# Attention with unnormalised probabilities, low halves on GpSimd, and an output that DMA transposes

## What was changed

The probabilities stay unnormalised: the exponential gets a bias of log 256 less the scaled row maximum, and its output is split as it is. The row maxima are plain reductions with one scaling for all four, and the exponentials wait for all of them. ScalarE makes the high halves in two parts in place of four, GpSimd the low halves in two parts, and two DMA transposes take the place of four. The product with V has P transposed as its stationary side and V as its moving side, so that bank 5 holds queries on partitions. VectorE normalises it on eviction into `ao_n`, ScalarE and GpSimd split this into `ao_hl`, and DMA transposes that into `aoT`, which `att_back` reads. The order of work on each engine is rewritten around that.

```diff
@@ -106,7 +106,7 @@
 def ao_at(it, h):
-    return (h - 2) * L if h >= 2 else (2 + h) * L + (it % 2) * 2 * L
+    return (h - 2) * 2 * L if h >= 2 else (2 + h) * 2 * L + (it % 2) * 4 * L
 def k_at(it):
@@ -165,9 +165,10 @@
             NP = NT * (NT + 1) // 2 * P
             p_e = tmp("p_e", 2 * NP)
             p_hl = tmp("p_hl", 4 * NP, f16)
-            pT = tmp("pT", 2 * 2 * NT * L, f16)
-            ao_h, ao_l = tmp("ao_h", (GH + 2) * L, f16), tmp("ao_l", (GH + 2) * L, f16)
-            sneg, ssum, sinv = tmp("sneg", 8), tmp("ssum", 8), tmp("sinv", 8)
+            pT = tmp("pT", 4 * NP, f16)
+            ao_n, ao_hl = tmp("ao_n", 2 * L), tmp("ao_hl", 4 * L, f16)
+            aoT = tmp("aoT", (GH + 2) * 2 * L, f16)
+            smax, sneg, ssum, sinv = tmp("smax", 8), tmp("sneg", 8), tmp("ssum", 8), tmp("sinv", GH * NT)
         stage_ctx = ExitStack()
         with stage_ctx:
@@ -234,6 +236,7 @@
         HGRN_BANKS, FFN_BANKS, ATT_BANKS, MIX_BANKS = (0, 1, 2, 3), (4, 5, 0, 1), (6, 7, 6, 7), (0, 1, 5, 3)
         Q_OFF = [sum(range(t + 1)) * P for t in range(NT)]
         S_TILES = ((2, ((3, 0),)), (3, ((2, 0), (0, 3 * P))), (4, ((1, 0),)))
+        P_PARTS = ((Q_OFF[3], NP), (0, Q_OFF[3]))
         @block.sync
@@ -280,14 +283,19 @@
             def flip_p(G):
                 need(eng, pv_ready, G - 1)
-                for qb in reversed(range(NT)):
-                    n = (qb + 1) * P
-                    eng.wait_ge(p_lo, 4 * G + NT - qb)
-                    at = (G % 2) * 2 * NP + 2 * Q_OFF[qb]
-                    to = (G % 2) * 2 * NT * L
-                    eng.dma_start_transpose(
-                        pT[:, to:to + 2 * NT * L].rearrange("p (j q) -> p j q", q=L)[:, 0:2 * (qb + 1), qb * P:(qb + 1) * P],
-                        p_hl[:, at:at + 2 * n]).then_inc(pT_in[G % 2], 16)
+                for part, (lo, hi) in enumerate(P_PARTS):
+                    eng.wait_ge(p_lo, 2 * G + part + 1)
+                    at, n = (G % 2) * 2 * NP + 2 * lo, 2 * (hi - lo)
+                    eng.dma_start_transpose(pT[:, at:at + n].rearrange("p (j q) -> p j q", q=P),
+                                            p_hl[:, at:at + n]).then_inc(pT_in[G % 2], 16)
+
+            def flip_ao(it, h):
+
+                need(eng, out_ready, X_ATT + NT * (it if h >= 2 else it - 1))
+                eng.wait_ge(ao_lo, GH * it + h + 1)
+                at, to = (h % 2) * 2 * L, ao_at(it, h)
+                eng.dma_start_transpose(aoT[:, to:to + 2 * L].rearrange("p (j q) -> p j q", q=P),
+                                        ao_hl[:, at:at + 2 * L]).then_inc(ao_in[h % 2], 16)
             def flip_y(n, b, blocks):
@@ -303,13 +311,21 @@
                 flip_p(GH * it)
                 if it < NKV * B - 1:
                     later_chunk(it + FIRST_ATT_CHUNK + 5, CH_ATT)
+                if it:
+                    flip_ao(it - 1, 2)
                 if ln:
                     flip_y(*ln, (0, 1))
                 flip_p(GH * it + 1)
+                if it:
+                    flip_ao(it - 1, 3)
                 if ln:
                     flip_y(*ln, (2, 3))
                 flip_p(GH * it + 2)
+                flip_ao(it, 0)
                 flip_p(GH * it + 3)
+                flip_ao(it, 1)
+            flip_ao(NKV * B - 1, 2)
+            flip_ao(NKV * B - 1, 3)
             eng.wait_ge(x_new, X_MIX)
             eng.dma_start(bias[:, :], bias_in).then_inc(late_in, 16)
@@ -467,20 +483,22 @@
             def weigh_v(it, h):
                 G, v0 = GH * it + h, (it % 2) * L
-                pe.wait_ge(pT_in[h % 2], 128 * it + 64 * (h // 2) + 64)
-                need(pe, ao_lo, G)
-                for kb in range(NT):
-                    o = (h % 2) * 2 * NT * L + 2 * kb * L
-                    i = mm3(bank[5][:, kb * P:L], cols(v_h, v0 + kb * P, P), cols(v_l, v0 + kb * P, P),
-                            pT[:, o + kb * P:o + L], pT[:, o + L + kb * P:o + 2 * L], kb == 0, kb == NT - 1)
+                pe.wait_ge(pT_in[h % 2], 64 * it + 32 * (h // 2) + 32)
+                need(pe, ao_full, G)
+                for qb in reversed(range(NT)):
+                    for kb in range(qb + 1):
+                        o = (h % 2) * 2 * NP + 2 * Q_OFF[qb] + 2 * kb * P
+                        i = mm3(bank[5][:, qb * P:(qb + 1) * P], pT[:, o:o + P], pT[:, o + P:o + 2 * P],
+                                cols(v_h, v0 + kb * P, P), cols(v_l, v0 + kb * P, P), kb == 0, kb == qb)
                 i.then_inc(pv_ready, 1)
             def att_back(it, t):
                 if t == 0:
-                    pe.wait_ge(ao_lo, GH * (it + 1))
+                    pe.wait_ge(ao_in[0], 32 * (it + 1))
+                    pe.wait_ge(ao_in[1], 32 * (it + 1))
                 pe.wait_ge(x_new, X_ATT + NT * it + t - 1)
-                back(ATT_BANKS[t], t, ao_h, ao_l, slot(it // B + NQ + 1) + W_AO, (0, 1, 2, 3), True, True,
+                back(ATT_BANKS[t], t, aoT[:, :], aoT[:, L:], slot(it // B + NQ + 1) + W_AO, (0, 1, 2, 3), True, True,
                      lambda c: ao_at(it, c)).then_inc(out_ready, 1)
             def values(it):
@@ -528,8 +546,6 @@
                     pe.wait_ge(v_lo, it + 1)
                     key(it + 1, 1)
                 scores(it, 2)
-                if prev:
-                    att_back(it - 1, 0)
                 pe.wait_ge(v_lo, it + 1)
                 weigh_v(it, 0)
                 if following:
@@ -541,6 +557,7 @@
                     pe.wait_ge(rp_read, T + 2)
                     mix_base(0, 0)
                 if prev:
+                    att_back(it - 1, 0)
                     att_back(it - 1, 1)
                 scores(it, 3)
                 if prev:
@@ -565,11 +582,10 @@
             def att_end(ln):
                 last = NKV * B - 1
                 weigh_v(last, 2)
+                weigh_v(last, 3)
                 mix_begin()
                 pe.wait_ge(x_new, X_MIX - NT)
-                transpose_ln(ln, (0,))
-                weigh_v(last, 3)
-                transpose_ln(ln, (1,))
+                transpose_ln(ln)
                 yT_there(ln)
                 for t in range(NT):
                     att_back(last, t)
@@ -761,29 +777,29 @@
             def exps(G, h):
                 e = (h % 2) * NP
                 o = (h % 2) * NT
-                n_done = 0
+                act.wait_ge(s_neg, G + 1)
+                need(act, p_lo, 2 * G - 2)
+                need(act, s_inv, G - 1)
                 for bk, parts in S_TILES:
-                    n_done += len(parts)
                     for qb, at in parts:
                         n = (qb + 1) * P
-                        act.wait_ge(s_neg, 4 * G + n_done)
                         nc.scalar.activation(p_e[:, e + Q_OFF[qb]:e + Q_OFF[qb] + n], bank[bk][:, at:at + n], ACT.Exp,
-                                             scale=-1.0, bias=sneg[:, o + qb:o + qb + 1],
+                                             scale=SCORE, bias=sneg[:, o + qb:o + qb + 1],
                                              accum_out=ssum[:, o + qb:o + qb + 1]).then_inc(s_exp, 1)
             def probs_hi(it, h):
-                act.wait_ge(s_inv, GH * it + h + 1)
-                need(act, pT_in[h % 2], 128 * it + 64 * (h // 2))
                 e = (h % 2) * NP
-                for qb in reversed(range(NT)):
-                    n, at = (qb + 1) * P, 2 * (e + Q_OFF[qb])
-                    nc.scalar.activation(p_hl[:, at:at + 2 * n].rearrange("p (k s c) -> p k s c", s=2, c=P)[:, :, 0, :],
-                                         p_e[:, e + Q_OFF[qb]:e + Q_OFF[qb] + n].rearrange("p (k c) -> p k c", c=P), ACT.Copy,
-                                         scale=sinv[:, (h % 2) * NT + qb:(h % 2) * NT + qb + 1]).then_inc(p_hi, 1)
+                need(act, pT_in[h % 2], 64 * it + 32 * (h // 2))
+                for (lo, hi), exped in zip(P_PARTS, (1, 4)):
+                    act.wait_ge(s_exp, 4 * (GH * it + h) + exped)
+                    nc.scalar.activation(p_hl[:, 2 * (e + lo):2 * (e + hi)].rearrange("p (k s c) -> p k s c", s=2, c=P)[:, :, 0, :],
+                                         p_e[:, e + lo:e + hi].rearrange("p (k c) -> p k c", c=P), ACT.Copy).then_inc(p_hi, 1)
             def ao_part(it, h):
-                act.wait_ge(pv_ready, GH * it + h + 1)
-                nc.scalar.activation(cols(ao_h, ao_at(it, h), L), bank[5][:, :], ACT.Copy, scale=S_A / (S_P * S_Q)).then_inc(ao_hi, 1)
+                act.wait_ge(ao_full, GH * it + h + 1)
+                need(act, ao_in[h % 2], 32 * it + 16 * (h // 2))
+                nc.scalar.activation(ao_hl[:, (h % 2) * 2 * L:(h % 2) * 2 * L + L], ao_n[:, (h % 2) * L:(h % 2 + 1) * L],
+                                     ACT.Copy).then_inc(ao_hi, 1)
             def next_chunk(it):
@@ -794,35 +810,34 @@
                 G, T = GH * it, 5 * it + 3
                 exps(G, 0)
-                rope_hi(T, 0, q_h[:, 2 * L:3 * L])
+                probs_hi(it, 0)
                 if prev:
```

(151 more changed lines are left out.)

## The program it belongs to

```python
xqkv = x @ Wqkv                      # x: layer-normed, 4 x 512 x 512
xq, xk = rope(xq), rope(xk)          # 16 query heads, 4 key heads of 128
xk, xv = repeat(xk, 4), repeat(xv, 4)
scores = einsum('bqhd,bkhd->bhqk', xq, xk) * HEAD_DIM ** -0.5 + causal_add
probs = softmax(scores, axis=-1)
attn = einsum('bhqk,bkhd->bqhd', probs, xv).reshape(B, S, q_size)
x = x + attn @ Wo
```

## Baseline

| | before |
|---|---|
| median of 3 runs | 1611.26 us (1609.22 to 1611.35) |
| profiled execution, time and span | 1611.53 us, span 1609.7 us |
| TensorE busy | 1463.5 us, 91% |
| VectorE busy | 976.9 us, 61% |
| ScalarE busy | 607.3 us, 38% |
| GpSimd busy | 276.8 us, 17% |
| 1350 to 1450 us: TensorE, VectorE busy, of 100 us | 83.60, 76.89 |
| 1450 to 1550 us: TensorE, VectorE busy, of 100 us | 71.52, 74.04 |

### One profiled run, no edit

The page is one execution under the profiler, slowest core; times in us unless marked ns, Lnnn a source line. Parts: engine busy times, 40 slices in busy tenths (PEclk is TensorE's granted clock), DMA queues, the critical chain, the costliest instruction groups (busy, mean ns, idle before and its releaser), DMA issues.

```text
span 1609.7 us, 26555 instructions
## 1 busy us (share of the span) xinstructions
PE 1463.5 (91%) x8320; PEld 739.5 (46%) x8320; DVE 976.9 (61%) x2037; ACT 607.3 (38%) x1300; POOL 276.8 (17%) x230
## 2 busy tenths in 40 slices
PE   6899999999999999997799989899999989888678
PEld 3444444444444444544445445454554545444334
DVE  5778763333333334556777677676776776777663
ACT  4454441211221122224544554545445545445200
POOL 1122210000000000003222222222223222221230
PEclk9999999999999999999899999999999999989879
DMA  6100010000010010002444333333233332334002
GB/s 225 40 1 20 20 40 20 25 34 20 20 39 20 20 33 17 16 17 50 81 67 76 81 71 76 65 77 60 62 78 81 68 78 65 75 66 92 7 27 78
DMA packets 196603, 84.83 MB, mean 53 GB/s; under 512 B 186704, under 2 KB 186704, under 8 KB 196560
## 3 DMA queue, kind: packets, MB, share of 16 engines
q1 hardware_dynamic: 196560, 84.29, 22.2%
HBM read 34.97 MB, written 4.19 MB: 24 GB/s over the span
## 4 chain that ended last, share of the span: by engine, by line
PE 48%; DVE 23%; issue 11%; ACT 9%; POOL 6%; DVEq 1%; ACTq 1%; DMA 0%; SPq 0%; POOLq 0%
PE bank L327 16%; PE bank L329 16%; PE bank L328 15%; POOL r_cos L1328 5%; DVE bank L1089 4%; DVE p_hl L1105 4%; DVE r_sin L1080 3%; ACT p_e L770 3%; DVE r_sin L1079 3%; DVE r_cos L1078 3%; ACT p_hl L780 2%; ACT w_h L664 1%; PE bank L358 1%; DVE ao_l L1112 1%; DVE y_l L931 1%
## 5 line engine op out<-in xcount | busy, mean ns | idle before, releaser
L327 PE MATMUL bank<-yT_h,w_h 128*128 (+1 forms) x1040 | 399.4, 384 | 27.7 <-DVE w_l L1135 15.9
L328 PE MATMUL bank<-yT_l,w_h 128*128 (+1 forms) x1040 | 398.9, 384 | 0.0
L329 PE MATMUL bank<-yT_h,w_l 128*128 (+1 forms) x1040 | 398.3, 383 | 0.0
L1328 POOL TENSOR_TENSOR r_cos<-r_cos,r_sin 128x512 f32<-128x512 f32 x80 | 101.3, 1266 | 495.4 <-DVE r_sin L1080 495.4
L327 PEld LDWEIGHTS bank<-yT_h,w_h 128*128 (+1 forms) x1040 | 102.6, 99 | 153.1 <-issue 32.4
L1048 DVE SCALAR_TENSOR_TENSOR gated<-bank,silu_g 128x512 f32<-128x512 f32 x64 | 44.2, 691 | 209.0 <-PE bank L329 208.7
L770 ACT ACTIVATE p_e<-bank,sneg 128x512 f32<-128x512 f32 (+3 forms) x256 | 131.8, 523 | 89.0 <-DVE bank L1089 89.0
L329 PEld LDWEIGHTS bank<-yT_h,w_l 128*128 (+1 forms) x1040 | 102.8, 99 | 123.6 <-issue 5.4
L759 ACT ACTIVATE w_h<-r_cos 128x512 f16<-128x512 f32 (+1 forms) x80 | 50.4, 629 | 280.7 <-POOL r_cos L1328 280.7
L328 PEld LDWEIGHTS bank<-yT_l,w_h 128*128 (+1 forms) x1040 | 102.6, 99 | 112.3 <-issue 4.0
L737 ACT ACTIVATE silu_g<-bank 128x512 f32<-128x512 f32 x64 | 38.1, 595 | 295.3 <-PE bank L329 295.3
(11 more groups left out here) (122 smaller groups left out, 2614.0 us busy)
## 6 DMA issues: line engine op xcount, KB each, us to landing
stage<-w_in SPq DMA_DIRECT2D x21, 768.0 KB, 4.3
stage<-w_in SPq DMA_DIRECT2D x20, 640.0 KB, 4.2
pT<-p_hl SPq DMA_TRANSPOSE x256, 2.8
out<-x SPq DMA_DIRECT2D x4, 1024.0 KB, 4.3
x<-x_in SPq DMA_DIRECT2D x3, 1024.0 KB, 8.4
x<-x_in SPq DMA_DIRECT2D x4, 256.0 KB, 3.4
rope_c<-rope_in SPq DMA_DIRECT2D x1, 256.0 KB, 9.9
rope_s<-rope_in SPq DMA_DIRECT2D x1, 256.0 KB, 9.4
```

Of the source, the lines that this page charges most:

```text
L327: nc.tensor.matmul(dst, ah, bh, start=first, stop=False)
L328: nc.tensor.matmul(dst, ah, bl, start=False, stop=False)
L329: return nc.tensor.matmul(dst, al, bh, start=False, stop=last)
L1328: nc.gpsimd.tensor_tensor(r_cos[:, s], r_cos[:, s], r_sin[:, s], ALU.add).then_inc(rp_sum, 1)
```

## On the chip

The edit saved 5.4% of the run time.

The changed kernel takes 1522.88 us (median of 4 runs, 1520.45 to 1526.8) against 1610.62 us for the kernel before, measured beside it: a ratio of 0.9459, 95% interval 0.9437 to 0.948.

A forecast was written before the change was run, and what follows sets the result against it. The prediction took TensorE, with short waits mainly on VectorE's low halves, to bound attention. About 2.9 us less a step over 15 steps (44 us), plus 3, less 2, gave -45 us: 1566 us, range 1538 to 1600.

The forecast's parts named there:

- TensorE's matmuls set the floor: Attention steps: a step's matmuls at the spacing seen take about 40 us, against 45.5 us a step.
- up to 5.5 us a step could go: Attention steps of 45.5 us: the most that could go above about 40 us of TensorE matmuls.
- VectorE, freed of the low halves of P: VectorE in attention: loses four low halves of 0.55 us a head and four accumulator reads of 0.138 us.
- the low half of V no longer queued behind them: VectorE's queue: V's low half, named for 11.2 us of TensorE's waits, no longer stands behind P's low halves.
- the later output blocks: TensorE in attention: output blocks start later, so the extra output transposes of 2.8 us each are off the path.
- 2.9 us less a step: Attention steps: about 2.9 us less each over 15 steps, 44 us.
- 3 us more at the end of attention: Last two attention steps, where VectorE is busiest: perhaps 3 us more gained.
- the longer way of the last output: Last attention output: its longer way takes back 2 us of the gain.
- The product with V transposed costs nothing: TensorE's product with V: 30 matmuls of 128 columns take 1.65 us against 1.63 for 12 wider ones, no price.
- 28.5 us a step on GpSimd: GpSimd in attention: rises from about 12 to 28.5 us a step, with 2.9 a head for P and 1.16 for output.
- the exponentials behind all four maxima: ScalarE's exponentials: wait about 1.5 us longer, with some 7 us of TensorE work between score sets.
- 2.8 us a transpose: Extra transposes of the attention output: 2.8 us each, off the path while the output blocks start later.

## Looking back

### Why the prediction was wrong: the direction held, the size and its reason did not

**Main cause.** The kernel became 88 us faster because work was put in another order in the engines' queues, above all on ScalarE. With nothing changed in the kernel before but three orders (ScalarE's high halves of the rotated queries and keys, in short the rotary halves, behind those of the probabilities and the attention output; the next chunk of weights split earlier; TensorE's first output block later) it took 1519.12 us against 1611.08, a ratio of 0.9426, where the full change has 0.9459. Of the three, the rotary halves alone gave 1538.19 us, 72 us; the weight chunk alone 1569.01 us; the output block alone 1625.72 us, which is slower.

This is how it works. ScalarE's queue in the kernel before (start, length, operation, and in brackets the idle time before it and who ended it):

```profile
1116.48 0.63 ACT L759 ACTIVATE w_h<-r_cos 128x512 f16<-128x512 f32 x1 [2.19 <-POOL r_cos L1328]
1117.02 0.58 ACT L786 ACTIVATE ao_h<-bank 128x512 f16<-128x512 f32 x1
```

and then VectorE and TensorE in the same stretch:

```profile
1117.63 0.69 DVE L1112 SCALAR_TENSOR_TENSOR ao_l<-bank,ao_h 128x512 f16<-128x512 f32 x1 [2.11 <-ACT ao_h L786]
1118.24 1.94 DVE L1105 SCALAR_TENSOR_TENSOR p_hl<-p_e,sinv,p_hl 128x512 f16<-128x512 f32 x4
1120.13 0.69 DVE L1135 SCALAR_TENSOR_TENSOR w_l<-bank,w_h 128x512 f32 x1
```

```profile
1118.38 0.39 PE L327 MATMUL bank<-pT,w_h 128*128 128x512 f16 x1 [0.37 <-DVE ao_l L1112]
1121.32 0.39 PE L327 MATMUL bank<-yT_h,w_h 128*128 x1 [1.14 <-DVE w_l L1135]
```

The product with V that `ao_h` reads was finished at about 1109, but ScalarE stood idle for 2.19 us, because the rotary half ahead of it in the queue waited for GpSimd's sum. GpSimd in turn had waited for VectorE's rotary products, which ended at 1115.10. VectorE then idled 2.11 us for `ao_h`, and its low halves of P and of V came later by as much, up to the waits of TensorE. Its longest, on the attention output ahead of the first output block, comes once a step:

```profile
1128.27 0.39 PE L327 MATMUL bank<-w_h,ao_h 128*128 x1 [2.33 <-DVE ao_l L1112]
```

The weight chunk stood behind a rotary half in the same way. ScalarE idled 4.27 us for GpSimd's sum, and VectorE then idled 3.87 us for the chunk's high half (L664):

```profile
1106.77 0.63 ACT L759 ACTIVATE w_h<-r_cos 128x512 f16<-128x512 f32 x1 [4.27 <-POOL r_cos L1328]
1107.35 1.27 ACT L664 ACTIVATE w_h<-stage  x1
```

So VectorE, GpSimd and ScalarE waited for one another in turn, and that set the pace more than any one engine's work. In these rows ScalarE starts nothing out of order; by the Trainium skill, "Perfetto Trace Analysis", section "Tensor Engine Instruction (MATMUL, LD_WEIGHTS)", ScalarE, VectorE and GpSimd take their instructions strictly in order, and the trace agrees. With the rotary half behind, the same line in the kernel with that order alone has no idle time before it:

```profile
1035.25 0.60 ACT L786 ACTIVATE ao_h<-bank 128x512 f16<-128x512 f32 x1
```

**What bounds the kernel.** The forecast said that TensorE's matmuls set the floor, at about 40 us a step of attention, and that up to 5.5 us a step could go. The floor held: the step went from 46.07 to 41.20 us, TensorE is busy for 411.04 of 412.00 us there, and with the orders alone the step is 40.27 us. The room was 6.1 us, since a step was 46.07 us long and not the 45.5 that counting eleven steps in 500 us had given. But TensorE's work did not set the pace before. Over the ten loop steps no wait of VectorE or ScalarE names it. And of two neighbouring steps the second has a faster output block and 1.4 us less of TensorE work, and it is as long as the first:

```profile
1028.00:1074.10 46.10, 42.27 (x270) 22.93 (x268) 33.40 (x83) 22.77 (x59) 12.12 (x10) 0.96 0.34 71
1074.10:1120.10 46.00, 40.89 (x269) 22.47 (x268) 33.30 (x82) 22.78 (x59) 12.12 (x10) 1.00 0.34 71
```

(Start:end, length, busy us of TensorE, of its weight loads, of VectorE, ScalarE and GpSimd, then TensorE's clock, the DMA share and GB/s.)

**Where the gain comes from.** The forecast gave it to VectorE, freed of the low halves of P, with the low half of V no longer queued behind them. That step failed. VectorE was not short of time but idle 12.7 of 46.07 us, and moving the low halves to GpSimd alone (the factor 1/sum left out of them) gave 1589.7 us, 21 us. With the low halves put back on VectorE the changed kernel took 1522.45 us, the same as 1522.88. The forecast read "TensorE waits for VectorE's `ao_l`" as too much work on VectorE; the next link, VectorE waiting for ScalarE (42.2 us in ten steps) and ScalarE for GpSimd (172.4 us in 50 waits), was in the same trace. Of the new orders it used only the later output blocks, as cover for the longer way of the output, though the diff had the others too.

**The size.** The forecast counted 2.9 us less a step, 44 us over 15 steps, and 3 us more at the end of attention. Measured were 4.87 us a step in the loop, and more outside it: 14.0 us in the first two steps and 19.6 us in the last three of attention. That is 82 us where 47 were counted. Taking all of the slack that it had found, 5.5 us over 15 steps, would also have given 82 us, in part by luck, since the room was 6.1 us a step and the transposed product took some of it back. It took about half, with no row that said why the rest should stay. The 2 us that it set against this, for the longer way of the last output, came out as 0.2 us (157.7 us behind the last low half of V against 157.5). The first and last steps have layer-norm work on ScalarE and VectorE, and TensorE's clock, granted at 0.91 and 0.94 there, rose to 0.96 and 1.00.

**The product with V transposed costs nothing.** So the forecast said, from the pace of short matmuls. By itself that is true: the 30 matmuls start over 1.67 us against 1.63 for the 12. But the step is 0.93 us longer than with the orders alone. The V projection behind the product, 48 matmuls of 128 columns, takes 3.67 us in a loop step, where it takes 2.68 us behind the 12 wide ones. In the changed kernel it runs at the usual pace at first and then in groups of three, 0.24 us from group to group where 0.17 is usual:

```profile
1029.41 0.22 PE L343 MATMUL bank<-w_h,yT_h 128*128 x1
...
1029.65 0.23 PE L343 MATMUL bank<-w_h,yT_h 128*128 x1
...
1029.89 0.23 PE L343 MATMUL bank<-w_h,yT_h 128*128 x1
```

The profile counts this as busy. The same 30 and 48 matmuls also stand in two steps that the program writes out outside TensorE's loop, and there the V projection takes 2.68 us; in the 13 steps of the loop it takes 3.62 to 3.73. What differs is the register instructions of TensorE's own sequencer, which work out the addresses in the loop. These are the first matmuls of each of the 16 groups of three, in a loop step with the register instructions beside them and then in a step outside the loop, where there are none (least, median and longest ns; first and last start):

```profile
L343 PE MATMUL bank<-w_h,yT_h x16: 219/227/228, 1028.9 to 1032.3; 128*128 x16
L343 PEldq FUSED_REGOPS  x13: 46/46/55, 1029.2 to 1032.2; - x13
```

```profile
L343 PE MATMUL bank<-w_h,yT_h x16: 219/219/219, 775.0 to 777.5; 128*128 128x128 f16 x16
```

So 78 short matmuls in a row are not slow as such. Behind the 12 wide ones the same loop code keeps the pace. The transposed product is thus not free in a loop, by about 1 us a step. That it is the register instructions is read from these rows; no run left them out.

**GpSimd and the exponentials.** The forecast's 28.5 us a step on GpSimd (its terms, 12 and four times 2.9 and 1.16, add up to 28.2) came out as 27.5, and neither this nor the exponentials behind all four maxima made TensorE wait in the loop. The later output, forecast at 2.8 us a transpose, lands in 3.4 us at the median and is hidden, but only because the first output block stands later: with the old orders in the changed kernel TensorE's first output block waited up to 11.1 us for it and the kernel took 1724.88 us. So the later block is a cost in the kernel before, where moving it alone took 16 us more, and seems to be a need in the changed one. That the latter is due to this order and not to the other two that were put back with it is read from the wait, not shown by a run with it alone.

**What the rest of the change is worth.** Unnormalised P, the transposed product and GpSimd's part together, on top of the orders: 0.9459 [0.9437, 0.948] against 0.9426 [0.941, 0.9441], nothing gained and perhaps 4 us lost. The slower V projection takes 9 us more in ten loop steps; the first two steps, 81.9 us against 86.4, give about half of it back.

### What to carry to other kernels

Where the bounding engine waits for an engine that is itself half idle, follow the wait on until it ends at an operation that stands behind another one's wait; moving one kind of operation back in that queue gave 72 us here, while moving 7 us of work a step off the engine named gave 21 us. Of a change that both moves work and rewrites orders, try the orders alone first. Check an order again whenever the way of a value gets longer: moving the first output block later cost 16 us in the one kernel and seems to be needed in the other.

### What the runs showed of the hardware

A wait of TensorE can cost more than it lasts. In the changed kernel with the old orders, the wait of 11 us and the block behind it (start:end, length, busy us of TensorE, of its weight loads, of VectorE, ScalarE and GpSimd, then TensorE's clock, the DMA share and GB/s):

```profile
1012.30:1025.20 12.90, 1.92 (x17) 1.12 (x16) 5.43 (x12) 6.87 (x19) 9.51 (x8) 0.66 0.80 164
1025.20:1030.10 4.90, 4.90 (x12) 1.85 (x13) 0.00 (x0) 0.00 (x0) 1.86 (x2) 0.51 0.00 0
```

The clock was granted at 0.51 behind the wait, near the lower level of 1.2 GHz, and the 12 matmuls of the output block took 4.95 us instead of 2.59. The wait alone does not decide it. In the kernel before, the same output block comes behind a wait of 2.33 to 2.40 us in every loop step, yet it took 4.28 us with a clock of 0.60 in every other step only, and 2.60 us in the steps between. The steps were 46.0 to 46.1 us long all the same, so there the slow block cost no time.

GpSimd's subtraction of the output's low half took 1.16 us at the median in the changed kernel, and 1.70 us once VectorE made the low halves of P (minimum, median and maximum ns; the changed kernel, then that one):

```profile
L1353 POOL TENSOR_TENSOR ao_hl<-ao_n,ao_hl x64: 1149/1160/1344, 762.2 to 1409.8; 128x512 f16<-128x512 f32 x64
```

```profile
L1357 POOL TENSOR_TENSOR ao_hl<-ao_n,ao_hl x64: 1152/1696/1877, 761.6 to 1407.5; 128x512 f16<-128x512 f32 x64
```

By the Trainium skill, "SBUF — State Buffer", section "SBUF: two separate sides", a VectorE operation with two SBUF inputs and a GpSimd operation that reads SBUF exclude each other. VectorE's low halves of P have two such inputs and ran beside the slower subtractions (one from 1059.01 to 1060.54 us, beside a subtraction of 1.67 us from 1059.88). The trace agrees with the rule, though no run took it apart from other causes. The kernel took no longer, 1522.45 us against 1522.88.
